# The mean of the residual as one more column of both products, its variance by ScalarE squares, gates on ScalarE

## The chip, the core and the metric

The kernel runs on one NeuronCore of a Trainium2 chip. The time is the device time of one launch in microseconds. Five engines run their own instruction streams in order and meet through semaphores: PE (TensorE; its weight loads are PEld), DVE (VectorE), ACT (ScalarE), POOL (GpSimd) and SP (SyncE, here for DMA issue only). ACT and POOL issue DMAs too, and such an issue holds up the instructions behind it on that engine.

## The reference, cut to what is computed

```python
x = x + gnn(layernorm(x), adj)          # x, adj: 128 graphs of 128 tokens x 128 features / x 128
x = x + moe(layernorm(x))

def gnn(x, adj):
    deg = adj.sum(-1); deg = where(deg != 0, deg, 1.0)
    norm_adj = deg[:, :, None] ** -0.5 * adj * deg[:, None, :] ** -0.5
    h = (norm_adj + max(alpha, 1e-10) * eye) @ x
    return h @ W.T + b

def moe(x):                              # 8 experts, the best 2 per token, D = 128, H = 256
    xn = (x - mean(x)) / sqrt(var(x) + 1e-5) * gamma + beta
    logits = xn @ Wr + br
    w = softmax(top 2 of logits)
    y = sum over the 2 experts e of w_e * (gelu(xn @ W1[e] + b1[e]) @ W2[e] + b2[e])

layernorm(x) = (x - mean) / sqrt(var + 1e-5)
```

The layer norm ahead of each part has no scale of its own, so the mixture normalises twice; the kernel folds both of its norms into one scale per token, S2 = ((1 + eps) var + eps^2) ** -0.5.

## The kernel before

The 128 graphs go through the GNN in 64 **phases** k of D = 2 graphs, N = 4 phases are a **step** s of T = 8 graphs, S = 16 steps in all. Of a phase PE does: `project(k)` (L1044), UB = x^T V for each graph, where V holds the centred W^T (columns 0 to 127), 8 columns that give logits from the convolved part (up to XC = 136) and 8 that give the logits of x itself (up to UC = 144); `convolve(k-1)` (L1054), CB = (A + alpha deg I) u_s; and `transposes(k+1)` of x and the adjacency. ACT evacuates UB with a scale per token, r_d, to u_s (`evacuate_u`, L562), copies the 8 logit columns of x to xbe (L564), and evacuates x^T (L551). DVE adds the bias to x (`add_bias`, L689), forms the residual x1e = CB * deg^-0.5 + xbe with its 8 logit columns (`residual`, L702), adds alpha deg I to the transposed adjacency (`evacuate_aT`, L679), and takes the moments of the residual: `residual_stats` (bn_stats per graph, L714) and once per step `norm_stats` (eight bn_aggr, L722, and var, L727).

The scales come from POOL once per step: `degree_pow` raises pow_in (8 columns var + eps of the input, 8 columns deg) to -1/2 in one power (L421), then r_d = the product of both halves (L426) and alpha_deg = alpha * deg (L427); `norm_pow` (L433) makes S2 from var. DVE makes pow_in in `scale_inputs(s+1)` (L661 to L668) at the first phase of a step.

The mixture is routed by pairs of experts: L = 28 lists, one per pair. In the step's later phases DVE does `choose` (logits, the two best, gap = second minus first, the code of the pair, hot = one-hot of the pair), PE `rank` (L1069, how many tokens of the same pair stand ahead), DVE `rows` (place L797, row_f L806, row_no L813, the row of each token in its list), ACT `lean_of` (th = tanh, L570), DVE `gates` (L786 to L789, the two softmax weights into two columns of x1e), and `assign` (from L829, which tiles are now full and which list each of the next jobs reads). POOL's `scatter` (L445) then sends the 8 graphs' rows of x1e (128 tokens x 140 floats: residual, S2, both gates, token number) to the lists in HBM by eight indirect DMAs, five before the next `norm_pow` and three behind it.

A **job** is a tile of 256 tokens of one pair: SP fetches its rows (xj) and weights (wj); DVE scales it (`scale_job`, xs_j L907), PE transposes it (L1104), ACT copies it (x_f, L592), PE runs layer 1 (H, L1088), ACT the GELUs (h, L584), PE layer 2 (Y, L1116 and L1120), DVE combines both experts with the gates and the residual (o_part, o, `close_job`, L889 and L894), and POOL writes it out by indirect DMA (L452). 92 jobs run; a table `slots[k]` gives each phase from about a third of the program its one or two jobs, spread over neighbouring phases; the last jobs run after the phases.

What sets the order is the code itself: every engine runs one loop over k with its parts in the order written. In DVE's loop these are add_bias(k), close and scale of a job, residual(k-1), evacuate_aT(k+1), residual_stats(k-1), and at the phase of the step that each belongs to norm_stats, scale_inputs, choose, rows, gates, assign and the input's stats. In ACT's loop they are evacuate_u(k), evacuate_xT(k+1), the loads of x and adjacency three steps ahead (k % 4 == 1), lean_of (k % 4 == 2), the job's x_f and GELUs, and the degrees. At the start a wide product makes the expert weights with W folded in, from L635 on ACT and L1015 on DVE beside the first phases.

## Time and profile before

| | before |
|---|---|
| median of 3 runs | 645.33 us (643.64 to 646.12) |
| the profiled execution | 642.56 us, span 640.8 us |
| PE busy | 525.6 us, 82%, 3746 instructions |
| weight loads (PEld) busy | 484.5 us, 76% |
| DVE busy | 438.7 us, 68%, 2244 instructions |
| ACT busy | 295.8 us, 46%, 999 instructions |
| POOL busy | 400.0 us, 62%, 439 instructions |
| mean granted TensorE clock | 0.905 of full speed |

The shares are means over stages that differ: up to about 62 us inputs and expert weights are prepared, then only the GNN and the routing run, from about 176 us jobs run beside them, and from about 408 us jobs alone. A view by windows gives the busy time by stage; a view of waits gives, for each engine and line, which instruction of which engine ended its idle time; the timeline lists instructions in order, each with its start, its length and, in brackets, the idle time before it and what ended that.

### The profile page before, as it was taken

Reading aid. Unit: us, or ns where it says so; the run is one execution under the profiler, and the core shown is the slowest. Engines: PE = TensorE matmul, PEld = TensorE weight load, DVE = VectorE, ACT = ScalarE, POOL = GpSimd, SP = SyncE. Lnnn points to the kernel's source line nnn. Section 1 sums busy time; section 2 is a strip of 40 time slices with the busy share of each in tenths; the row PEclk is TensorE's granted clock in tenths of the full one; section 3 lists DMA queues with packets and bytes.
Section 4 is the critical chain, followed back from the end, with each engine's and each line's share of the span. In section 5 each row is a group of like instructions: output and inputs, shape, how many; then the busy total and the mean of one; then the engine's idle time right before and its main releaser. Section 6 shows DMA issues by size and latency. Waiting matters only on the chain. (4 is left out here: it accounts for less than half of the span.)

```text
span 640.8 us, 14881 instructions
## 1 busy us (share of the span) xinstructions
PE 525.6 (82%) x3746; PEld 484.5 (76%) x3746; DVE 438.7 (68%) x2244; ACT 295.8 (46%) x999; POOL 400.0 (62%) x439
## 2 busy tenths in 40 slices
PE   6676666666557897979798787899999999999993
PEld 5555555555447786969788776899999999999992
DVE  2698999999979688878887765354545545545451
ACT  2544434444324626446453333454555555545540
POOL 1624888888756377777677576755555455555553
PEclk8787777877777988889898998999999999999998
DMA  8639423333248637563644637788777676655200
GB/s 243 171 129 241 133 88 96 109 97 100 90 127 262 181 102 224 145 195 103 197 126 144 186 103 234 220 268 279 230 248 228 209 224 202 205 170 179 72 6 14
DMA packets 87341, 105.43 MB, mean 165 GB/s; under 512 B 13529, under 2 KB 65151, under 8 KB 87257
## 3 DMA queue, kind: packets, MB, share of 16 engines
q1 hardware_dynamic: 49056, 73.08, 38.7%
q0 software_dynamic: 9984, 17.61, 8.2%
q10 hardware_dynamic: 28216, 13.79, 8.0%
q8 instruction: 31, 0.51, 0.3%
q14 instruction: 54, 0.43, 0.2%
HBM read 78.22 MB, written 29.86 MB: 169 GB/s over the span
## 5 line engine op out<-in xcount | busy, mean ns | idle before, releaser
L452 POOL DMA_INDIRECT out_dram<-o,xj x184 | 181.7, 988 | 120.1 <-DVE o L894 78.2
L445 POOL DMA_INDIRECT pair_lists<-x1e,row_no x128 | 128.1, 1001 | 69.7 <-issue 69.0
L889 DVE SCALAR_TENSOR_TENSOR o_part<-Y,xj 128x128 f32<-128x128 f32 x184 | 56.0, 346 | 130.0 <-PE Y L1120 130.0
L1120 PEld LDWEIGHTS Y<-wj,h 128*128 128x128 f32 x1024 | 135.0, 206 | 4.2
L1120 PE MATMUL Y<-wj,h 128*128 128x128 f32 x1024 | 134.9, 289 | 0.0
L584 ACT ACTIVATE h<-H,wj 128x256 f32<-128x256 f32 x256 | 103.5, 474 | 24.8 <-PE H L1088 13.7
L562 ACT ACTIVATE u_s<-UB,r_d 128x136 f32<-128x136 f32 x128 | 40.7, 370 | 134.6 <-PE UB L1044 96.9
L1044 PE MATMUL UB<-V,xT 128*128 128x144 f32 x256 | 53.5, 339 | 16.4 <-ACT xT L551 16.4
L1088 PE MATMUL H<-x_f,wj 128*128 128x256 f32 x264 | 63.7, 385 | 0.0
L1054 PE MATMUL CB<-u_s,a2T 128*128 128x136 f32 x256 | 48.0, 316 | 16.8 <-DVE x1e L702 16.6
L1044 PEld LDWEIGHTS UB<-V,xT 128*128 128x128 f32 x256 | 42.0, 223 | 25.9 <-ACT xT L551 24.5
L592 ACT ACTIVATE x_hi<-X 128x256 fp32r<-128x256 f32 x59 | 22.7, 384 | 83.6 <-PE X L1104 83.6
L894 DVE SCALAR_TENSOR_TENSOR o<-Y,xj,o_part 128x128 f32<-128x128 f32 x184 | 56.1, 347 | 3.2
L421 POOL TENSOR_TENSOR pow_out<-pow_in,minus_half 128x16 f32<-128x16 f32 x16 | 47.1, 2943 | 15.2 <-DVE pow_in L668 14.9
L1054 PEld LDWEIGHTS CB<-u_s,a2T 128*128 128x128 f32 x256 | 40.9, 220 | 20.4 <-issue 19.7
L1120 PEld LDWEIGHTS Y<-W_sb,h 128*128 128x128 f32 x448 | 54.7, 192 | 0.7
L1120 PE MATMUL Y<-W_sb,h 128*128 128x128 f32 x448 | 54.5, 275 | 0.0
L1088 PEld LDWEIGHTS H<-x_f,wj 128*128 128x128 f32 x264 | 48.6, 194 | 5.5
L907 DVE TENSOR_TENSOR xs_j<-xj 128x256 f32<-128x256 f32 x92 | 38.3, 416 | 17.1 <-DMA xj<-pair_lists 17.1
L584 ACT ACTIVATE h<-H,b_sb 128x256 f32<-128x256 f32 x112 | 43.9, 476 | 10.6 <-PE H L1092 10.6
L1116 PE MATMUL Y<-wj,ones_bf 128*128 128x512 bf16 x64 | 25.5, 398 | 26.7 <-DVE o L894 26.1
L679 DVE SCALAR_TENSOR_TENSOR a2T<-ident,alpha_deg,TB 128x128 f32<-128x128 f32 x128 | 38.2, 339 | 7.1 <-POOL alpha_deg L427 3.8
(167 smaller groups left out, 1084.1 us busy)
## 6 DMA issues: line engine op xcount, KB each, us to landing
wj<-w_table SPq DMA_DIRECT2D x62, 417.0 KB, 4.1
wj<-w_table SPq DMA_DIRECT2D x66, 289.0 KB, 3.4
xj<-pair_lists SPq DMA_DIRECT2D x92, 140.0 KB, 3.0
xt<-in_x_dram ACTq DMA_DIRECT2D x26, 256.0 KB, 3.9
...
```

What stands on the lines that cost most here:

```text
L421: nc.gpsimd.tensor_tensor(pow_out[:, p], pow_in[:, :], minus_half[:, :], ALU.pow).then_inc(pow_out_ready, 1)
L445: nc.gpsimd.indirect_dma_start(out=lists[:, :], out_offset=bass.IndirectOffsetOnAxis(ap=row_no[:, p, t:t + 1], axis=0), in_=x1e[:, p, t, : ...
L452: nc.gpsimd.indirect_dma_start(out=out_rows, out_offset=bass.IndirectOffsetOnAxis(ap=xj[:, j % NX, i, TOK:TOK + 1].bitcast(U32), axis=0), ...
L562: nc.scalar.activation(u_s[:, k % 2, t, :], UB[:, 2 * P * t:2 * P * t + XC], ACT.Copy, scale=r_d[:, s % NR, g:g + 1])
L584: nc.scalar.activation(h[:, j % 2, i, c], H[i][:, c * Q:(c + 1) * Q], ACT.Gelu, bias=b1_of(j, i, c)).then_inc(gelu_done, 1)
L889: last = nc.vector.scalar_tensor_tensor(o_part[:, i, :], Y[:, 2 * P * i:2 * P * i + P], xj[:, m, i, GLO:GLO + 1], xj[:, m, i, 0:P], ALU.mu ...
L894: last = nc.vector.scalar_tensor_tensor(o[:, k, i, :], Y[:, 2 * P * i + P:2 * P * (i + 1)], xj[:, m, i, GHI:GHI + 1], o_part[:, i, :], ALU ...
L907: nc.vector.tensor_tensor(xs_j[:, j % 2], xj[:, k, :, 0:P], xj[:, k, :, S2:S2 + 1].broadcast_to([P, 2, P]), ALU.mult).then_inc(xs_ready, 1)
L1044: last = nc.tensor.matmul(UB[:, 2 * P * t:2 * P * t + UC], xT[:, k % 2, t * P:(t + 1) * P], V[:, :], start=True, stop=True)
L1054: last = nc.tensor.matmul(CB[:, 2 * P * t:2 * P * t + XC], a2T[:, k % 2, t * P:(t + 1) * P], u_s[:, k % 2, t, :], start=True, stop=True)
L1088: last = nc.tensor.matmul(bank, w1_of(j, i, 0, c), x_f[:, j % 2], start=True, stop=True)
L1120: last = nc.tensor.matmul(y[:, t, i, :], h[:, j % 2, i, c, t * P:(t + 1) * P], w2_of(j, i, c), start=False, stop=(i == 1 and t == 1 and c ...
```

## The change

The residual's mean is no longer taken by DVE. V, the second product's right side u_s, xbe and x1e get one more column, which carries minus the mean of a row through both products (ZC = 137 columns instead of 136, UC = 146 instead of 144); the column is the routing weights' side with -1/128 in each row, and b_mean adds the bias's part. So DVE's `residual` writes minus the mean of x1 into the S2 column. ACT's new `moments(k-1)` squares each graph's 128 columns with that column as bias and sums the squares; `variances` turns a step's eight sums into var2. DVE's residual_stats and norm_stats are gone.

The input's scale takes one power: pow_in's first half is now (var + eps) * deg, made by one DVE operation, so the power gives r_d itself, and POOL's product is gone; alpha_deg moves from POOL to ACT (`alpha_degrees`). The gates move from DVE to ACT: DVE makes lean = (first_low - 0.5) * gap in `choose`, ACT does tanh and both gate columns. DVE's lower, upper and sign go; the pair's code is now (64 + i)(64 + j). The row number is written as an integer by the reduction itself, without the cast.

```diff
     FAR = 1 << 19
     XC = P + E
-    UC = XC + E
-    ROW = UC - 4
+    MC = E + 1
+    ZC = P + MC
+    UC = ZC + MC
+    ROW = XC + 4
     S2, GLO, GHI, TOK = XC, XC + 1, XC + 2, XC + 3
     B1 = 2 * C * P
...
                 pool.wait_ge(pow_in_ready, s + 1)
                 if s >= NR:
                     pool.wait_ge(x1_ready, N * (s - NR + 1))
+                    pool.wait_ge(u_ready, N * (s - NR + 1))
                 nc.gpsimd.tensor_tensor(pow_out[:, p], pow_in[:, :], minus_half[:, :], ALU.pow).then_inc(pow_out_ready, 1)
-                if s >= NR:
-                    pool.wait_ge(u_ready, N * (s - NR + 1))
-                    pool.wait_ge(a2T_ready, N * (s - NR + 1))
-                pool.wait_ge(pow_out_ready, s + 1)
-                nc.gpsimd.tensor_tensor(r_d[:, p], pow_out[:, p, 0:T], pow_out[:, p, T:2 * T], ALU.mult)
-                nc.gpsimd.tensor_scalar(alpha_deg[:, p], pow_in[:, T:2 * T], alpha_eff[:, :], None, ALU.mult) \
-                    .then_inc(scales_ready, 1)
 
             def norm_pow(s):
...
                 act.wait_ge(u_ps, k + 1)
-                act.wait_ge(scales_ready, s + 1)
+                act.wait_ge(pow_out_ready, s + 1)
                 if k >= 2:
                     act.wait_ge(c_ps, k - 1)
                     act.wait_ge(x1_ready, k - 1)
                 for t in range(D):
                     g = D * (k % N) + t
-                    nc.scalar.activation(u_s[:, k % 2, t, :], UB[:, 2 * P * t:2 * P * t + XC], ACT.Copy,
-                                         scale=r_d[:, s % NR, g:g + 1])
-                nc.scalar.activation(xbe[:, k % 2, :, P:XC], per_graph(UB, XC, UC), ACT.Copy).then_inc(u_ready, 1)
-
-            def lean_of(s):
-                act.wait_ge(gap_ready, s + 1)
+                    nc.scalar.activation(u_s[:, k % 2, t, :], UB[:, 2 * P * t:2 * P * t + ZC], ACT.Copy,
+                                         scale=pow_out[:, s % NR, g:g + 1])
+                nc.scalar.activation(xbe[:, k % 2, :, P:ZC], per_graph(UB, ZC, UC), ACT.Identity, bias=b_mean[:, :]) \
+                    .then_inc(u_ready, 1)
+
+            def alpha_degrees(s):
+                act.wait_ge(pow_in_ready, s + 1)
+                if s == 0:
+                    act.wait_ge(alpha_ready, 1)
+                if s >= NR:
+                    act.wait_ge(a2T_ready, N * (s - NR + 1))
+                nc.scalar.activation(alpha_deg[:, s % NR], pow_in[:, T:2 * T], ACT.Copy, scale=alpha_eff[:, :]) \
+                    .then_inc(alpha_deg_ready, 1)
+
+            def moments(k):
+
+                s = k // N
+                act.wait_ge(x1_ready, k + 1)
+                if k >= 1:
+                    act.wait_ge(x1_sq_ready, k)
+                if s >= 1 and k % N == 0:
+                    act.wait_ge(var2_ready, s)
+                for t in range(D):
+                    g = D * (k % N) + t
+                    last = nc.scalar.activation(squares[:, t, :], x1e[:, s % NR, g, 0:P], ACT.Square,
+                                                bias=x1e[:, s % NR, g, S2:S2 + 1], accum_out=x1_sq[:, g:g + 1])
+                last.then_inc(x1_sq_ready, 1)
+
+            def variances(s):
+                act.wait_ge(x1_sq_ready, N * (s + 1))
                 if s >= 1:
-                    act.wait_ge(lean_ready, s)
-                nc.scalar.activation(th[:, :], gap[:, :], ACT.Tanh, scale=-0.5).then_inc(th_ready, 1)
+                    act.wait_ge(s2_ready, s)
+                nc.scalar.activation(var2[:, :], x1_sq[:, :], ACT.Copy, scale=(1.0 + EPS) / P, bias=EPS * EPS) \
+                    .then_inc(var2_ready, 1)
+
+            def gates(s):
+                p = s % NR
+                act.wait_ge(lean_ready, s + 1)
+                if s >= 1:
+                    act.wait_ge(gates_ready, s)
+                nc.scalar.activation(th[:, :], lean[:, :], ACT.Tanh, scale=-1.0).then_inc(th_ready, 1)
+                act.wait_ge(th_ready, s + 1)
+                if s >= NR:
+                    act.wait_ge(rows_sent[p], 16 * T * (s // NR))
+                nc.scalar.activation(x1e[:, p, :, GLO], th[:, :], ACT.Copy, scale=0.5, bias=0.5)
+                nc.scalar.activation(x1e[:, p, :, GHI], th[:, :], ACT.Copy, scale=-0.5, bias=0.5).then_inc(gates_ready, 1)
 
             def gelus(j):
                 for i in range(2):
...
+                if 0 <= k - 1 < KP:
+                    moments(k - 1)
+                if k % N == 0 and k >= N:
+                    variances(k // N - 1)
+                if k % N == 1 and k // N + 1 < S and k >= N:
+                    alpha_degrees(k // N + 1)
                 if k % N == 2 and k >= 6:
-                    lean_of((k - 6) // N)
+                    gates((k - 6) // N)
                 for j in slots[k]:
                     job_slot(j)
                 if k < 2:
...
             def evacuate_aT(k):
                 s = k // N
-                dve.wait_ge(scales_ready, s + 1)
+                dve.wait_ge(alpha_deg_ready, s + 1)
                 dve.wait_ge(xT_ready, k + 1)
                 if k >= 2:
                     dve.wait_ge(c_ps, k - 1)
...
-
-            def residual_stats(k):
-                s = k // N
-                dve.wait_ge(x1_ready, k + 1)
-                if s >= 1 and k % N == 0:
-                    dve.wait_ge(x1_mv_ready, s)
-                for t in range(D):
-                    g = D * (k % N) + t
-                    last = nc.vector.bn_stats(x1_stats[:, g, :], x1e[:, s % NR, g, 0:P])
-                last.then_inc(x1_stats_ready, 1)
-
-            def norm_stats(s):
-                dve.wait_ge(x1_stats_ready, N * (s + 1))
-                if s >= 1:
-                    dve.wait_ge(var2_ready, s)
-                for t in range(T):
-                    last = nc.vector.bn_aggr(x1_mv[:, t, :], x1_stats[:, t, :])
-                last.then_inc(x1_mv_ready, 1)
-                dve.wait_ge(x1_mv_ready, s + 1)
-                if s >= 1:
-                    dve.wait_ge(s2_ready, s)
-                nc.vector.tensor_scalar(var2[:, :], x1_mv[:, :, 1], 1.0 + EPS, EPS * EPS, ALU.mult, ALU.add) \
-                    .then_inc(var2_ready, 1)
 
             def choose(s):
                 p = s % NR
...
                     dve.wait_ge(code_ready, s)
-                    dve.wait_ge(sign_ready, s)
-                nc.vector.tensor_tensor(lower[:, :], top_i[:, :, 0], top_i[:, :, 1], ALU.min)
-                nc.vector.tensor_tensor(upper[:, :], top_i[:, :, 0], top_i[:, :, 1], ALU.max)
+                nc.vector.tensor_scalar(second[:, :], top_i[:, :, 1], 64.0, None, ALU.add)
                 nc.vector.tensor_tensor(first_low[:, :], top_i[:, :, 0], top_i[:, :, 1], ALU.is_lt).then_inc(order_ready, 1)
                 dve.wait_ge(order_ready, s + 1)
                 if s >= 1:
                     dve.wait_ge(hot_ready, s)
-                nc.vector.scalar_tensor_tensor(code[:, :], lower[:, :], float(E), upper[:, :], ALU.mult, ALU.add) \
+                    dve.wait_ge(th_ready, s)
+                nc.vector.scalar_tensor_tensor(code[:, :], top_i[:, :, 0], 64.0, second[:, :], ALU.add, ALU.mult) \
                     .then_inc(code_ready, 1)
-                if s >= 1:
-                    dve.wait_ge(lean_ready, s)
-                nc.vector.tensor_scalar(sign[:, :], first_low[:, :], 2.0, -1.0, ALU.mult, ALU.add).then_inc(sign_ready, 1)
+                nc.vector.scalar_tensor_tensor(lean[:, :], first_low[:, :], -0.5, gap[:, :], ALU.add, ALU.mult).then_inc(lean_ready, 1)
...
                 nc.vector.tensor_tensor(hot[:, :, :], codes[:, None, :].broadcast_to([P, T, L]),
                                         code[:, :, None].broadcast_to([P, T, L]), ALU.is_equal).then_inc(hot_ready, 1)
 
-            def gates(s):
-                p = s % NR
-                dve.wait_ge(th_ready, s + 1)
-                dve.wait_ge(sign_ready, s + 1)
-                if s >= 1:
-                    dve.wait_ge(gates_ready, s)
-                nc.vector.tensor_tensor(lean[:, :], th[:, :], sign[:, :], ALU.mult).then_inc(lean_ready, 1)
-                dve.wait_ge(lean_ready, s + 1)
...
-                    dve.wait_ge(row_no_ready, s)
-                nc.vector.reduce_sum(row_f[:, :], place[:, :, :], AX.X).then_inc(row_f_ready, 1)
+                if s >= NR:
+                    dve.wait_ge(rows_sent[p], 16 * T * (s // NR))
+                with nc.allow_low_precision("row numbers below 2 ** 24 are whole in fp32, and kept whole"):
+                    nc.vector.reduce_sum(row_no[:, p], place[:, :, :], AX.X).then_inc(row_no_ready, 1)
                 if s == S - 1:
                     dve.wait_ge(run_ready, S)
                     nc.vector.tensor_copy(ends[0:1, 0, :], run[0:1, :]).then_inc(ends_ready, 1)
-                dve.wait_ge(row_f_ready, s + 1)
-                if s >= NR:
-                    dve.wait_ge(rows_sent[p], 16 * T * (s // NR))
-                nc.vector.tensor_copy(row_no[:, p], row_f[:, :]).then_inc(row_no_ready, 1)
                 if s == S - 1:
                     dve.wait_ge(ends_ready, 1)
...
                 for j in early:
                     tail_of(j + 1)
-                if 0 <= k - 1 < KP:
-                    residual_stats(k - 1)
-                if k % N == 0 and k >= N:
-                    norm_stats(k // N - 1)
                 if k < 2:
                     stats(1, k)
```

On POOL, one step in the stage without jobs, first of the kernel before: the power and the two products behind it, five scatters of the step, S2 (x1e from var) and the token numbers of the next one, and the last three scatters.

```order
L421 TENSOR_TENSOR pow_out<-pow_in,minus_half 128x16
L426 TENSOR_TENSOR r_d<-pow_out 128x8
L427 TENSOR_SCALAR alpha_deg<-pow_in,alpha_eff 128x8
L445 DMA pair_lists<-x1e,row_no 466176x140 x5
L433 TENSOR_TENSOR x1e<-var,minus_half 128x8
L434 IOTA x1e 128x8
L445 DMA pair_lists<-x1e,row_no 466176x140 x3
```

The same place of the changed kernel:

```order
L422 TENSOR_TENSOR pow_out<-pow_in,minus_half 128x16
L439 DMA pair_lists<-x1e,row_no 466176x140 x5
L427 TENSOR_TENSOR x1e<-var,minus_half 128x8
L428 IOTA x1e 128x8
L439 DMA pair_lists<-x1e,row_no 466176x140 x3
L422 TENSOR_TENSOR pow_out<-pow_in,minus_half 128x16
```

The two operations between the power and the first scatter have left POOL; nothing else there is in another order.

On ACT, in the stage with jobs, the end of a phase with loads (k % 4 == 1) and the next phase, first of the kernel before (u_s, xbe and xT are the evacuations, xt and at the loads, x_f and h the job's copy and GELUs):

```order
L533 DMA xt<-in_x_dram 128x4x128
L534 DMA at<-in_adj_dram 128x4x128
L592 ACTIVATE x_f<-X 128x256
L584 ACTIVATE h<-H,wj 128x256 x4
L562 ACTIVATE u_s<-UB,r_d 128x136 x2
L564 ACTIVATE xbe<-UB 128x2x8
L551 ACTIVATE xT<-TB 128x256
L570 ACTIVATE th<-gap 128x8
L592 ACTIVATE x_f<-X 128x256
L584 ACTIVATE h<-H,wj 128x256 x4
```

The same place of the changed kernel (squares are `moments`, th and the two x1e the gates):

```order
L527 DMA at<-in_adj_dram 128x4x128
L579 ACTIVATE squares,x_sq<-x1e 128x128 x2
L566 ACTIVATE alpha_deg<-pow_in,alpha_eff 128x8
L622 ACTIVATE x_f<-X 128x256
L614 ACTIVATE h<-H,wj 128x256 x4
L555 ACTIVATE u_s<-UB,pow_out 128x137 x2
L557 ACTIVATE xbe<-UB,b_mean 128x2x9
L544 ACTIVATE xT<-TB 128x256
L579 ACTIVATE squares,x_sq<-x1e 128x128 x2
L595 ACTIVATE th<-lean 128x8
L599 ACTIVATE x1e<-th 128x8
L600 ACTIVATE x1e<-th 128x8
```

The squares of a phase stand ahead of the job's x_f and h in every phase, alpha_deg once per step behind the loads, and the two gate columns behind th.

On DVE, in the phase of a step in which rows and assign stand, from place to the assignment, first of the kernel before:

```order
L797 TENSOR_TENSOR place<-RB,hot 128x224
L802 COPY run<-RB 128x28
L806 TENSOR_REDUCE row_f<-place 128x8
L813 CAST row_no<-row_f 128x8
L786 TENSOR_TENSOR lean<-th,sign 128x8
L788 TENSOR_SCALAR x1e<-lean 128x8
L789 TENSOR_SCALAR x1e<-lean 128x8
L829 SCALAR_TENSOR_TENSOR pend_i<-run,done 128x28
L834 TENSOR_SCALAR tiles_i<-pend_i 128x28
```

The same place of the changed kernel:

```order
L802 TENSOR_TENSOR place<-RB,hot 128x224
L807 COPY run<-RB 128x28
L812 TENSOR_REDUCE row_no<-place 128x8
L831 SCALAR_TENSOR_TENSOR pend_i<-run,done 128x28
L836 TENSOR_SCALAR tiles_i<-pend_i 128x28
```

The cast of the row numbers and the three operations of the gates are no longer between the reduction and the assignment.

## Rows read from the trace of the kernel before

**Rows 1.** Windows: stretch, length, busy PE, PEld, DVE, ACT, POOL, PEclk, DMA, GB/s.

```profile
62.00:176.00 114.00, 70.03 (x399) 58.13 (x400) 104.56 (x664) 46.54 (x227) 93.94 (x92) 0.80 0.35 101
...
204.00:370.00 166.00, 143.66 (x981) 133.08 (x981) 135.16 (x747) 80.28 (x279) 115.13 (x115) 0.93 0.55 162
...
408.00:641.00 233.00, 221.58 (x1870) 216.64 (x1869) 114.09 (x364) 116.82 (x299) 125.01 (x127) 0.99 0.59 183
```

**Rows 2.** Waits: total us, count, longest; POOL in 62:176, then PE in 176:408.

```profile
POOL pair_lists L445 <- issue: 18.6, 57, 0.6
...
PE Y L1116 <- DVE o L894: 26.1, 8, 4.2
```

**Rows 3.** Timeline of POOL around one power: start, length, instruction, [idle before it].

```profile
67.98 2.94 POOL L421 TENSOR_TENSOR pow_out<-pow_in,minus_half 128x16 f32<-128x16 f32 x1
...
71.28 0.33 POOL L427 TENSOR_SCALAR alpha_deg<-pow_in,alpha_eff 128x8 f32<-128x8 f32 x1
...
72.21 1.27 POOL L445 DMA_INDIRECT pair_lists<-x1e,row_no  x1 [0.61 <-issue]
```

**Rows 4.** Timeline of POOL and PE where they wait, first scatter of step 0.

```profile
43.90 1.67 POOL L433 TENSOR_TENSOR x1e<-var,minus_half 128x8 f32<-128x8 f32 x1 [12.16 <-DVE var L727]
...
55.90 1.24 POOL L445 DMA_INDIRECT pair_lists<-x1e,row_no  x1 [6.79 <-issue]
...
177.94 1.68 POOL L433 TENSOR_TENSOR x1e<-var,minus_half 128x8 f32<-128x8 f32 x1 [2.22 <-DVE var L727]
...
196.88 1.25 PE L1054 MATMUL CB<-u_s,a2T 128*128 128x136 f32 x4 [3.43 <-DVE x1e L702]
```

**Rows 5.** Groups by form: line, operation, count, busy us, mean ns, idle before.

```profile
L714 DVE BATCH_NORM_STATS2 x_stats<-x1e 128x6 f32<-128x128 f32 x128 | 30.6, 280 | 0.1
...
L722 DVE BATCH_NORM_AGGREGATE x_mv<-x_stats 128x2 f32<-128x6 f32 x128 | 10.3, 153 | 0.5
...
L544 ACT ACTIVATE unused<-at 128x128 f32<-128x128 f32 x128 | 37.7, 302 | 2.2 <-issue 1.8 <-DMA at<-in_adj_dram 0.4
...
L544 ACT ACTIVATION_READ_ACCUMULATOR unused<-at 128x1 f32 x128 | 24.9, 195 | 0.0
...
L562 ACT ACTIVATE u_s<-UB,r_d 128x136 f32<-128x136 f32 x128 | 40.7, 370 | 134.6 <-PE UB L1044 96.9 <-DVE x1e L702 24.9 <-issue 4.9
```

**Rows 6.** Timeline: the last w_sb of DVE's at the start.

```profile
40.47 0.69 DVE L1015 TENSOR_TENSOR w_sb<-Y,w_sb 128x512 fp32r<-128x512 f32 x1 [0.21 <-ACT w_sb L640]
```

**Rows 7.** Timeline of DVE from the row numbers to the assignment.

```profile
304.68 0.39 DVE L806 TENSOR_REDUCE row_f<-place 128x8 f32<-128x224 f32 x1
305.10 0.17 DVE L813 CAST row_no<-row_f 128x8 uint32<-128x8 f32 x1
...
305.56 0.18 DVE L829 SCALAR_TENSOR_TENSOR pend_i<-run,done 128x28 int32<-128x28 f32 x1
```

**Rows 8.** Timeline of ACT and PE around x_f, the GELUs and layer 1.

```profile
240.28 0.38 ACT L592 ACTIVATE x_f<-X 128x256 f32<-128x256 f32 x1 [3.60 <-issue]
...
241.65 1.89 PE L1088 MATMUL H<-x_f,wj 128*128 128x256 f32 x8
...
289.73 1.70 ACT L584 ACTIVATE h<-H,wj 128x256 f32<-128x256 f32 x4 [0.43 <-PE H L1088]
...
294.00 1.89 PE L1088 MATMUL H<-x_f,wj 128*128 128x256 f32 x8
```

**Rows 9.** Timeline of PE behind two waits, and layer 2 at full clock.

```profile
283.42 0.38 PE L1116 MATMUL Y<-wj,ones_bf 128*128 128x512 bf16 x1 [4.18 <-DVE o L894]
...
283.64 3.51 PE L1120 MATMUL Y<-wj,h 128*128 128x128 f32 x16
...
290.61 1.95 PE L1120 MATMUL Y<-wj,h 128*128 128x128 f32 x16
...
407.66 0.44 PE L1104 MATMUL X<-ident,xs_j 128*128 128x128 f32 x2 [2.27 <-DVE xs_j L907]
...
407.94 1.89 PE L1088 MATMUL H<-x_f,wj 128*128 128x256 f32 x8
```

75 lines of the change are left out of this document (39 added, 36 removed).

## The prediction

> **What bounds the kernel now.** I read the busy time by stage first, then the waits by engine, then the order of time around the waits. In 62 to 176 us DVE is busy 104.56 of 114 us, PE 70.03, ACT 46.54; POOL shows 93.94 [rows 1]. DVE looks like the bound, but the waits say otherwise: in this stage POOL's scatters wait only for "issue", 18.6 us in 57 pieces of at most 0.6 us [rows 2]. One step of POOL is eight scatters, the power for the second norm, the power for the scales, then the product r_d and alpha_deg; its first scatter in one step stands at 55.90 [rows 4], in the next at 72.21 [rows 3], a period of 16.3 us, and in the stage POOL has no wait for another engine of any size [rows 2]. POOL and DVE are nearly level there, POOL a hair ahead, so a DVE saving alone buys nothing in this stage. In 204 to 370 us PE is busiest (143.66 of 166) and from 408 us it is full at clock 0.99 [rows 1]. What PE loses between is one wait per step: the second layer waits for DVE's o, 26.1 us in 8 pieces in 176 to 408 [rows 2], because DVE does the row numbers, the gates and the assignment of tiles right before that o. After 408 us nothing is touched; a gain must be made before and is then kept whole.
>
> **The change part by part.**
>
> *POOL's step (C).* r_d and alpha_deg leave POOL. The power ends at 67.98 + 2.94 = 70.92, alpha_deg at 71.28 + 0.33 = 71.61 [rows 3]: 0.69 us a step goes. From the scatter at 55.90 (step 0) [rows 4] to the end of the stage there are seven periods: 7 x 0.69 = **-4.8 us**. Upper bound: if the 0.61 us of issue before the next scatter [rows 3] now passes beside the power, 7 x 1.1 = -7.7. Lower bound: 0, if the row numbers come late; choice, rank and row numbers follow the norm's power while POOL does three scatters and the second power, and by the order of time both end about together. I take the value between because that chain loses two small operations too.
>
> *DVE and ACT where DVE paces (B, D).* Per phase DVE drops a pair of bn_stats (30.6 us / 64 = 0.48), per step eight bn_aggr (10.3 / 16 = 0.64) [rows 5]. ACT gets two Squares per phase. No row shows Square with an operand per partition as bias: from below it is L544's copy with a sum, 302 ns, from above L562's scaled copy, 370 ns, each pair with one read of the accumulator, 195 ns, that shows [rows 5]; 0.7 to 0.95 us per pair, I take 0.8. The Trainium skill (ScalarE: Activation LUTs, What ACT_TABLE_LOAD costs) says that each such operand adds about 93 ns; by it a Square is an estimated 395 ns, a pair 0.98 us, and term A below 0.5 us larger. No row here separates that operand.
> B: the norm's power of step 0 starts at 43.90 after a wait for DVE, the first scatter at 55.90 [rows 4]. Between the residual and the choice DVE loses two pairs and the aggregates, 0.96 + 0.64 = 1.6, while ACT's variance comes about 0.5 earlier than DVE's did: choice, rank and first scatter some **-1.5 us**, bounds 0 and -2.
> D: in 170 to 202 us DVE has the assignment but PE is not full; POOL waits 2.22 us for the variance at 177.94, PE 3.43 us for DVE's x1e at 196.88 [rows 4]. DVE loses two pairs and the aggregates (1.6) and the row cast and gates (0.46, below) before the first; ACT's squares put 0.4 back: -1.6. The second loses a pair (0.48) and 0.46 more: **-2.6 us** in all, bounds -1.2 and -4.
>
> *The start (A).* ACT runs densely through the wide product of the weights, and DVE's last w_sb at 40.47 waits for ACT's half [rows 6]. Three pairs of squares and alpha_deg of step 1 now stand before it: 3 x 0.8 + 0.3 = 2.7. Against that the first u_s no longer waits for r_d and alpha_deg (0.5), and DVE has two more one-column operations (0.2): **+2.4 us**, bounds 0 (hidden behind PE's products) and +3.
>
> *PE's wait once per step (E).* From the reduce at 304.68 to the first operation of the assignment at 305.56 DVE takes 0.88 us; the cast row ends the reduce's share at 305.10, 0.42 after its start [rows 7]. Cast and gates go: 0.46 us from rank to o. Seven steps have such a wait (26.1 in eight pieces, one of them a remainder [rows 2]): -3.2. Dropping bn_stats shortens it only where DVE is later than PE's rank; in two steps DVE waits for fetched rows instead, there -0.6 each, and the last steps' variance by ACT -0.4: **-4.8 us**, bounds -2 and -7.
>
> *ACT's queue in front of the GELUs (F).* The squares of pair k-1 wait for DVE's residual, and behind them stand the copy x_f and the GELUs of the job. In an ordinary phase the GELUs end at 289.73 + 1.70 = 291.43 and PE's next first layer starts at 294.00 [rows 8], so 0.8 to 1.3 us later is covered. Where ACT also issues loads it is not: x_f waits 3.60 us for issue, starts at 240.28, and PE starts at 241.65 [rows 8]; squares and alpha_deg add 1.1 there. Two such phases: +1.5. The 137th and two more columns of the products add 0.013 us a phase to PE, +0.3 in 24 phases. **+1.8 us**, bounds +0.5 and +6. The gates on ACT have 3 us of PE's own wait over them. One table load stands in ACT's order before and after, so Square costs none.
>
> Sum: 2.4 - 1.5 - 4.8 - 2.6 - 4.8 + 1.8 = -9.5 us. The profiled execution took 642.56 us (span 640.80 and 1.76 around it), so it would take 633.1; it lay 2.8 us below the median of 645.33, and I carry the difference over: **635.8 us**.
>
> **The rivals.**
>
> 1. *PE's clock holds after the waits.* After the wait of 4.18 us the sixteen second-layer products take 3.51 us; after 2.27 us at 407.66 the first-layer ones take their usual 1.89 [rows 9]. At full clock the former take 1.95 [rows 9], so each long wait costs 1.56 us more, the engine at 1.2 GHz for a while. The seven waits are 26.1 / 7 = 3.7 us on the mean; if E brings them all below some 2.3 us, 7 x 1.56 = 10.9 us come back as well: 624.9. For it: 2.27 us left the clock up [rows 9]. Against it: 0.5 to 1.1 us off 3.7 leaves about 3. The Trainium skill (TensorE: Matmul & The Clock Gate, Why this matters for your kernels) warns of idle gaps between bursts for this reason; the trace agrees (4.18 us dropped it, 2.27 us did not).
>
> 2. *POOL waits for row numbers or gates instead.* The chain named in C ends level with POOL's power, and the gates now come from ACT, behind squares that wait for DVE. If either is 0.7 us late in each step, C is 0, and with later scatters the fetched rows are later and E falls to about -3: 645.33 - 3 = 642 us, no change that can be told. For it: the level finish. Against: ACT is idle over half of this stage [rows 1].
>
> 3. *ACT becomes the bound of the mixed stage: slower.* ACT's queue is in order; squares, variance, alpha_deg and gates are 4 x 0.8 + 0.2 + 0.3 + 0.6 = 4.3 us a step, and each waits for DVE. It decides from the point at which residual + squares + x_f + the first half of the GELUs end after PE's next first layer: the cover is 2.6 us [rows 8]. If DVE's residual comes later than that in most of the 24 phases from 204 us on, the squares' 0.8 us lie on PE's path each time: +19, 635.8 + 19 = 655 us. Against it: DVE gets 3 us a step lighter, and the one phase in which it is late is the one in which PE waits for it anyhow.
>
> **How the numbers follow.** Forecast 0.60, rival 1 0.13, rival 2 0.15, rival 3 0.12. A measurement of this kernel can tell about 0.5% from no change (3.2 us), so faster is below 642.1: 0.60 + 0.13 = 0.73; the same is rival 2, 0.15; slower is rival 3, 0.12. Range: from rival 1's time less its last us, 624, to rival 2's with the upper bounds of A and F, 645; left out are rival 3 and a few parts of the tails. The forecast's own range by the bounds is 629 to 641.
>
> **What would show it.** Right: POOL's first scatters some 15.6 us apart in 72 to 170 us, still waiting for nothing but issue; the last w_sb near 43 us; the second layer's waits for o near 3 us each, followed by slow products; DVE under 0.8 busy in the second stage and the time unchanged by it. Wrong: scatters waiting for gates or row numbers (rival 2), first-layer products waiting for h or x_f in most phases (rival 3), full clock right after the waits (rival 1). The sum is wrong if a pair of squares takes far over 1 us, or if the odd width of 137 slows PE or DVE by more than its column.

## The result, and the profile after

The changed kernel takes 624.57 us (median of 4 runs, 623.29 to 625.80), the kernel before 644.73 us in the same measurements (643.64 to 646.12): a ratio of 0.9686, 95% interval 0.9657 to 0.9715. It is 20 us faster where 9.5 were forecast: the direction was right, the size half of what came.

The windows of the changed kernel that answer to [rows 1], with the same columns (stretch, length, busy time of PE, PEld, DVE, ACT and POOL, granted clock, DMA share, GB/s):

```profile
62.00:176.00 114.00, 72.76 (x426) 62.48 (x427) 94.36 (x574) 76.52 (x381) 95.01 (x84) 0.82 0.46 119
204.00:370.00 166.00, 145.47 (x1022) 132.68 (x1020) 122.69 (x646) 102.91 (x404) 119.72 (x114) 0.97 0.57 166
408.00:623.00 215.00, 203.26 (x1721) 198.90 (x1718) 105.19 (x335) 107.15 (x274) 112.79 (x115) 0.98 0.58 177
```

A window of fixed times holds more of the work in the faster kernel. In 62 to 176 us DVE is no longer near full (104.56 before, 94.36 now) and POOL is the busiest; in 204 to 370 us PE's clock is 0.97 instead of 0.93. To see where the time went, equal work has to be compared. S2, POOL's first power for each step, is a good marker: it stands once per step. Timeline rows of POOL's S2, of the changed kernel for steps 0, 1, 8 and 9 (start, length, instruction, idle before it and what ended that), then of the kernel before for steps 1 and 9; those of before for steps 0 and 8 are in [rows 4]:

```profile
46.43 1.67 POOL L427 TENSOR_TENSOR x1e<-var,minus_half 128x8 f32<-128x8 f32 x1 [15.48 <-ACT var L587]
62.38 1.69 POOL L427 TENSOR_TENSOR x1e<-var,minus_half 128x8 f32<-128x8 f32 x1
...
168.52 1.68 POOL L427 TENSOR_TENSOR x1e<-var,minus_half 128x8 f32<-128x8 f32 x1 [2.35 <-ACT var L587]
192.85 1.68 POOL L427 TENSOR_TENSOR x1e<-var,minus_half 128x8 f32<-128x8 f32 x1 [2.50 <-ACT var L587]
```

```profile
62.43 1.69 POOL L433 TENSOR_TENSOR x1e<-var,minus_half 128x8 f32<-128x8 f32 x1
...
201.49 1.68 POOL L433 TENSOR_TENSOR x1e<-var,minus_half 128x8 f32<-128x8 f32 x1 [2.87 <-DVE var L727]
```

| stretch of equal work | before | after | difference | forecast |
|---|---|---|---|---|
| start to S2 of step 0 | 43.90 | 46.43 | +2.5 | A +2.4 |
| S2 of step 0 to step 1 | 18.53 | 15.95 | -2.6 | B -1.5 |
| step 1 to step 8, seven periods | 115.51 | 106.14 | -9.4 | C -4.8 |
| step 8 to step 9 | 23.55 | 24.33 | +0.8 | D -2.6 |
| step 9 to the end of the span | 439.31 | 429.65 | -9.7 | E and F -3.0 |
| span | 640.8 | 622.5 | -18.3 | -9.5 |

So two stretches carry the excess: the stage without jobs (C) and the stage with jobs (E and F). D did not come, which cancels some of it.

The stage with jobs. The waits of PE in 180 to 376 us of the changed kernel (total us, count, longest), which answer to PE's row in [rows 2]:

```profile
PE Y L1117 <- DVE o L896: 19.5, 7, 3.5
...
PE H L1089 <- ACT h L614: 0.9, 3, 0.3
PE X L1105 <- ACT x_f L622: 0.9, 2, 0.5
```

The wait for o fell from 26.1 to 19.5 us, 6.6 less. PE's clock behind that wait changed too. Timeline of PE in the changed kernel, three of the seven places: the first product behind the wait, and the second layer after it (compare [rows 9]; where the profile cut the group of sixteen, the count says so):

```profile
216.11 0.59 PE L1117 MATMUL Y<-wj,ones_bf 128*128 128x512 bf16 x1 [3.02 <-DVE o L896]
216.49 3.29 PE L1121 MATMUL Y<-wj,h 128*128 128x128 f32 x16
...
271.14 0.38 PE L1117 MATMUL Y<-wj,ones_bf 128*128 128x512 bf16 x1 [2.30 <-DVE o L896]
271.35 1.83 PE L1121 MATMUL Y<-wj,h 128*128 128x128 f32 x15
...
348.03 0.38 PE L1117 MATMUL Y<-wj,ones_bf 128*128 128x512 bf16 x1 [2.49 <-DVE o L896]
348.24 2.92 PE L1121 MATMUL Y<-wj,h 128*128 128x128 f32 x16
```

After 3.02 us of standing idle sixteen products take 3.29 us, after 2.30 us fifteen take 1.83: the clock stayed at 2.4 GHz (granted clock 1.00 from 264.80 to 290.37 us). That is so in three of the seven steps (waits of 2.93, 2.30 and 2.25 us), in none before: 3 x 1.56 = 4.7 us. In the other four steps the sixteen products take 2.85 to 3.31 us; summed over all seven places they take 23.9 us before and 18.2 after, 5.7 less.

The price of the squares, from the groups by form (columns as in [rows 5]):

```profile
L579 ACT ACTIVATE squares<-x1e 128x128 f32<-128x128 f32 x128 | 50.3, 396 | 98.3 <-DVE x1e L745 68.6 <-issue 15.5 <-PE TB L1036 14.2
L579 ACT ACTIVATION_READ_ACCUMULATOR squares<-x1e 128x1 f32 x128 | 24.5, 191 | 0.0
```

A Square with a bias per partition takes 396 ns, above both rows that bounded it (302 and 370), but it overlaps its neighbours: in the rows of one phase a pair with its reads lies between 264.41 and 265.29, 0.88 us where 0.8 was taken. The Trainium skill (ScalarE: Activation LUTs, What ACT_TABLE_LOAD costs) adds some 93 ns for such an operand, which gave an estimate of 395 ns; the trace agrees (396).

### The profile page after: what moved, and what is told of

Same layout as the page of the kernel before. It is cut to its first block and busy times, and to the rows that moved or that the text cites. A ratio compares the mean times of both kernels' runs of the same rounds, so it can differ in the third digit from the quotient of the medians.

```text
span 622.5 us, 14852 instructions
## 1 busy us (share of the span) xinstructions
PE 521.4 (84%) x3746; PEld 481.5 (77%) x3746; DVE 394.9 (63%) x1895; ACT 353.6 (57%) x1319; POOL 389.4 (63%) x407
## 5 line engine op out<-in xcount | busy, mean ns | idle before, releaser
L439 POOL DMA_INDIRECT pair_lists<-x1e,row_no x128 | 125.8, 983 | 66.0 <-DVE row_no L812 32.0
L1121 PEld LDWEIGHTS Y<-wj,h 128*128 128x128 f32 x1024 | 129.0, 198 | 4.6
L1121 PE MATMUL Y<-wj,h 128*128 128x128 f32 x1024 | 129.2, 281 | 0.0
L614 ACT ACTIVATE h<-H,wj 128x256 f32<-128x256 f32 x256 | 100.9, 474 | 13.7 <-PE H L1093 10.3
L579 ACT ACTIVATE squares<-x1e 128x128 f32<-128x128 f32 x128 | 50.3, 396 | 98.3 <-DVE x1e L745 68.6
L1045 PE MATMUL UB<-V,xT 128*128 128x146 f32 x256 | 55.6, 348 | 24.3 <-ACT xT L544 23.7
L1055 PE MATMUL CB<-u_s,a2T 128*128 128x137 f32 x256 | 48.8, 320 | 7.4 <-DVE x1e L745 7.3
L722 DVE SCALAR_TENSOR_TENSOR a2T<-ident,alpha_deg,TB 128x128 f32<-128x128 f32 x128 | 38.5, 341 | 18.8 <-issue 15.7
L1055 PEld LDWEIGHTS CB<-u_s,a2T 128*128 128x128 f32 x256 | 43.0, 228 | 8.7 <-issue 8.6
L555 ACT ACTIVATE u_s<-UB,pow_out 128x137 f32<-128x137 f32 x128 | 40.6, 371 | 11.0 <-PE UB L1045 8.2
```

Source lines behind the costliest of these rows:

```text
L439: nc.gpsimd.indirect_dma_start(out=lists[:, :], out_offset=bass.IndirectOffsetOnAxis(ap=row_no[:, p, t:t + 1], axis=0), in_=x1e[:, p, t, : ...
L555: nc.scalar.activation(u_s[:, k % 2, t, :], UB[:, 2 * P * t:2 * P * t + ZC], ACT.Copy, scale=pow_out[:, s % NR, g:g + 1])
L579: last = nc.scalar.activation(squares[:, t, :], x1e[:, s % NR, g, 0:P], ACT.Square, bias=x1e[:, s % NR, g, S2:S2 + 1], accum_out=x1_sq[:, ...
L614: nc.scalar.activation(h[:, j % 2, i, c], H[i][:, c * Q:(c + 1) * Q], ACT.Gelu, bias=b1_of(j, i, c)).then_inc(gelu_done, 1)
L1045: last = nc.tensor.matmul(UB[:, 2 * P * t:2 * P * t + UC], xT[:, k % 2, t * P:(t + 1) * P], V[:, :], start=True, stop=True)
L1055: last = nc.tensor.matmul(CB[:, 2 * P * t:2 * P * t + ZC], a2T[:, k % 2, t * P:(t + 1) * P], u_s[:, k % 2, t, :], start=True, stop=True)
```

## The experiments

Each kernel was timed beside the kernel before, which took 644.73 us in the measurements of the changed kernel and 644.16, 643.19 and 642.00 us in the three later series; differences between series are therefore given by the ratios to it as well.

First the three parts, one at a time: POOL's part (the two small operations leave POOL), the gates' part (gates, sign and cast leave DVE) and the moments' part (squares on ACT).

**POOL's part alone, on the kernel before.**

```diff
-                nc.gpsimd.tensor_tensor(r_d[:, p], pow_out[:, p, 0:T], pow_out[:, p, T:2 * T], ALU.mult)
-                nc.gpsimd.tensor_scalar(alpha_deg[:, p], pow_in[:, T:2 * T], alpha_eff[:, :], None, ALU.mult) \
-                    .then_inc(scales_ready, 1)
...
+                nc.scalar.activation(alpha_deg[:, s % NR], pow_in[:, T:2 * T], ACT.Copy, scale=alpha_eff[:, :]) \
+                    .then_inc(alpha_deg_ready, 1)
...
+                nc.vector.scalar_tensor_tensor(pow_in[:, 0:T], x_mv[:, :, 1], EPS, pow_in[:, T:2 * T], ALU.add, ALU.mult) \
+                    .then_inc(pow_in_ready, 1)
```

> The kernel before with POOL's part of the change alone: one power gives r_d, alpha_deg is made by ACT; moments and gates stay on DVE. Theory: the two small operations cost POOL 1.35 us a step with the pause and the slow first scatter behind them (16.2 us from S2 to S2 before, 14.8 after the change), and in 62 to 176 us POOL sets the pace, so this part alone brings nearly the whole of that stage: S2 to S2 near 14.9 us, 7 x 1.3 = 9 us, 636 us. Rival: DVE, busy 104.56 of 114 us there (14.9 us of a period of 16.2), takes over at once; S2 to S2 stays at 15.5 us or more, POOL waits for DVE's row numbers, and the time falls by 2 to 5 us only, to 640 to 643.

Measured: 643.21 us, ratio to the kernel before 0.9981 (0.9957 to 1.0006): nothing. The period from S2 to S2 is 16.46 us. POOL has the two operations less and simply waits. Timeline of that kernel, the last gate column of DVE and the first scatter of the step:

```profile
101.82 0.17 DVE L799 TENSOR_SCALAR x1e<-lean 128x8 f32<-128x8 f32 x1
...
102.77 1.22 POOL L438 DMA_INDIRECT pair_lists<-x1e,row_no  x1 [1.45 <-issue]
```

and the same two instructions of the kernel before:

```profile
103.70 0.17 DVE L789 TENSOR_SCALAR x1e<-lean 128x8 f32<-128x8 f32 x1
...
104.65 1.27 POOL L445 DMA_INDIRECT pair_lists<-x1e,row_no  x1 [0.61 <-issue]
```

The scatter starts 0.78 us after the gates' end in both (101.99 to 102.77, 103.87 to 104.65), whatever POOL did before it, and so it does in each of steps 1 to 15 of both. So the 0.61 us "issue" of [rows 3] was no pause of POOL's: it was the wait for DVE's gates, which the view does not name. (The row numbers end at a nearly constant distance too, 1.17 us ahead; that they are not what the scatter waits for shows below, where the gates come early from ACT and it starts 0.29 us behind the row numbers.) The rival was right that another wait takes over at once, though its row numbers were the wrong one and the time lies a little above its 640 to 643; the theory that POOL paced this stage fell.

**POOL's part taken back, from the changed kernel.** The same lines the other way round.

> The changed kernel with POOL's part taken back: r_d and alpha_deg on POOL again, moments and gates stay on ACT. Theory (POOL paces 62 to 176 us): S2 to S2 is 16.2 us again, the whole stage's 9.4 us are lost, the stage with jobs keeps its gain: 624.6 + 9.4 = 634 us. Rival (the stage's gain came from a lighter DVE): S2 to S2 stays near 15 us and the time within 2 us of 624.6.

Measured: 634.28 us, 9.7 more than the changed kernel (10.0 by the ratios 0.9841 and 0.9686). The total is what the theory said, but not its parts: the period is 15.81 us, not 16.2, the seven periods lose 6.1 us where 9.4 were expected, and the stage from step 9 on, which was to keep its gain, loses 3.3. So the same part is worth nothing alone and 9.7 us when the other two are there. In the trace the scatter now follows POOL's own work:

```profile
108.53 0.60 POOL L428 TENSOR_SCALAR alpha_deg<-pow_in,alpha_eff 128x8 f32<-128x8 f32 x1
...
109.31 1.09 POOL L446 DMA_INDIRECT pair_lists<-x1e,row_no  x1 [0.19 <-issue]
```

The row numbers were there 1.46 us earlier (the reduction ended at 107.85). That gives POOL's own length with the two operations: 15.8 us. (The profiled run of this kernel was 5 us above its median; the excess lies ahead of the second S2, so only the period and the stage with jobs are read from it.)

**The gates taken back.**

```diff
-                nc.scalar.activation(x1e[:, p, :, GLO], th[:, :], ACT.Copy, scale=0.5, bias=0.5)
-                nc.scalar.activation(x1e[:, p, :, GHI], th[:, :], ACT.Copy, scale=-0.5, bias=0.5).then_inc(gates_ready, 1)
...
+                nc.vector.tensor_tensor(lean[:, :], th[:, :], sign[:, :], ALU.mult).then_inc(lean_ready, 1)
+                dve.wait_ge(lean_ready, s + 1)
+                nc.vector.tensor_scalar(x1e[:, p, :, GLO], lean[:, :], 0.5, 0.5, ALU.mult, ALU.add)
+                nc.vector.tensor_scalar(x1e[:, p, :, GHI], lean[:, :], -0.5, 0.5, ALU.mult, ALU.add).then_inc(gates_ready, 1)
...
+                nc.vector.tensor_copy(row_no[:, p], row_f[:, :]).then_inc(row_no_ready, 1)
```

> The changed kernel with the gates, the sign and the cast of the row numbers back on DVE. Theory: before the change POOL's first scatter of a step started 0.78 us after DVE's gate columns (103.87 to 104.65), not after POOL's own work, so the gates stand in the loop from S2 over choice, rank and gates to the next S2; back on DVE they lengthen it by about 0.7 us where POOL now has no slack (S2 to S2 15.3 to 15.6 instead of 14.8, +4 us), and PE's wait for o by 0.46 us in six steps, whose clock then falls again (+2.8 and up to +4.7): 630 to 636 us. Rival: the gates are worth only their 0.46 us where PE waits for o, +3 us: 627 to 628 us, S2 to S2 unchanged.

Measured: 638.56 us, 14.0 more (15.9 by the ratios), over the upper end of what was expected: the seven periods lose 5.0 us, and the stage from step 9 on 8.7. The period is 15.71 us, and again the first scatter stands 0.78 us behind the gates (103.47 to 104.25):

```profile
103.30 0.17 DVE L807 TENSOR_SCALAR x1e<-lean 128x8 f32<-128x8 f32 x1
...
104.25 1.22 POOL L443 DMA_INDIRECT pair_lists<-x1e,row_no  x1 [1.30 <-issue]
```

With jobs the wait for o is 20.8 us in 6 pieces, 3.47 on the mean, and the clock fell behind all of them (the windows from row numbers to row numbers show 0.88 to 0.94, the changed kernel 0.93 to 1.00):

```profile
PE Y L1134 <- DVE o L912: 20.8, 6, 3.7
```

**The moments taken back.** bn_stats per graph, bn_aggr and the variance on DVE, no squares on ACT.

```diff
-                if 0 <= k - 1 < KP:
-                    moments(k - 1)
-                if k % N == 0 and k >= N:
-                    variances(k // N - 1)
...
+                if 0 <= k - 1 < KP:
+                    residual_stats(k - 1)
+                if k % N == 0 and k >= N:
+                    norm_stats(k // N - 1)
```

> The changed kernel with the moments of x1 back on DVE (bn_stats per graph, bn_aggr and variance per step), the rest as changed; ACT makes no squares. Theory: the loop from S2 over choice, rank and row numbers to the next S2 runs through DVE, which gets 4 x 0.48 + 0.64 = 2.6 us a step back; from 62 to 176 us DVE paces again instead of POOL, S2 to S2 15.5 to 16.2 us, +5 to +9; with jobs the wait for o is a few tenths longer and its clock falls in each step, +4, the squares on ACT are gone, -2: 632 to 636 us. Rival: gates and POOL's part alone are the gain; S2 to S2 stays below 15 us and the time between 622 and 627 us.

Measured: 633.21 us, 8.6 more, as the theory said (12.9 by the ratios 0.9886 and 0.9686, so the size is less sure than the period). The period is 16.15 us, nearly that of before; the start is 3 us shorter (S2 of step 0 at 43.30), the stage with jobs 3.3 longer. POOL now waits for DVE at two places: at the first scatter for the row numbers (8.1 us in 7 pieces in 62 to 176 us) and where S2 needs the variance (4.8 us in 5):

```profile
100.61 0.39 DVE L810 TENSOR_REDUCE row_no<-place 128x8 uint32<-128x224 f32 x1
...
101.29 1.03 POOL L439 DMA_INDIRECT pair_lists<-x1e,row_no  x1 [0.70 <-DVE row_no L810]
...
107.83 1.68 POOL L427 TENSOR_TENSOR x1e<-var,minus_half 128x8 f32<-128x8 f32 x1 [0.32 <-DVE var L745]
```

The scatter starts 0.29 us behind the row numbers (101.00 to 101.29), 0.28 to 0.31 in all sixteen steps, with the gates there 3 us and more earlier.

The four together, with the period S2 to S2 (steps 1 to 7) and the time from S2 of step 9 to the end of the span:

| kernel | period | step 9 to end | median | ratio to before |
|---|---|---|---|---|
| before | 16.22 | 439.3 | 644.7 | 1 |
| POOL's part alone | 16.46 | 441.8 | 643.2 | 0.9981 |
| all but POOL's part | 15.81 | 432.9 | 634.3 | 0.9841 |
| all but the gates | 15.71 | 438.3 | 638.6 | 0.9932 |
| all but the moments | 16.15 | 433.0 | 633.2 | 0.9886 |
| the whole change | 14.81 | 429.7 | 624.6 | 0.9686 |

Each part undone alone brings the period back to 15.7 to 16.2: three limits lie nearly level there, and only the three parts together pass below them all. The losses of the three undone parts, 9.7 + 14.0 + 8.6 = 32.3 us (38.7 by the ratios), are far more than the 20 of the whole, which is the mark of it. The gates and the moments were not run alone.

The next two are on the wait for o and the clock behind it.

**The input statistics one phase later.** Four bn_stats (0.86 us) stand on DVE between the assignment and o.

```diff
-                if k % N >= 2 and k // N + 2 < S:
-                    stats(k // N + 2, k % N - 2)
+                if k % N == 3 and k // N + 2 < S:
+                    stats(k // N + 2, 0)
+                    stats(k // N + 2, 1)
```

> The changed kernel with the first half of the input statistics (four bn_stats, 0.86 us, which stand between the assignment and the o that PE waits for) moved one phase later on DVE. Theory: PE's wait for o once per step is 0.86 us shorter (2.3 to 3.5 us now), about 6 x 0.86 = 5.2 us, and the four second layers that still run at half clock behind that wait run at full clock, 4 x 1.56 = 6.2 us: 613 to 615 us. Rival: the work only moves, PE waits for o or x_f in the next phase instead and the clock falls there: 622 to 625 us.

Measured: 618.52 us (615.53 to 619.80), 6.0 less; the forecast 613 to 615 was missed by the median, and only the profiled run came near it. In that run the waits are 2.24 us or less in the six steps, the clock is 1.00 in each, and ACT is the next that PE waits for. Timeline of PE at the longest of them, and the waits in 180 to 376 us:

```profile
212.39 0.38 PE L1118 MATMUL Y<-wj,ones_bf 128*128 128x512 bf16 x1 [2.24 <-DVE o L896]
212.60 1.61 PE L1122 MATMUL Y<-wj,h 128*128 128x128 f32 x13
```

```profile
PE Y L1118 <- DVE o L896: 14.4, 7, 3.5
PE X L1106 <- ACT x_f L622: 3.0, 5, 0.9
...
PE H L1090 <- ACT h L614: 1.6, 5, 0.3
```

Against the changed kernel the wait for o falls by 5.1 us, those for x_f and h rise from 1.8 to 4.6: half of the gain goes back to ACT's queue, in which the squares stand ahead of x_f.

**PE filled.** Twelve products of no use, written where nothing reads them, ahead of the second layer that waits for o; before them PE waits until DVE has read the ranks that stand beside that place.

```diff
                     layer1(j)
+                if fill:
+                    pe.wait_ge(run_ready, step + 1)
+                    pe.wait_ge(place_ready, step + 1)
+                for _ in range(fill):
+                    nc.tensor.matmul(RB[:, 3 * P:4 * P], ident[:, :], ident[:, :], start=True, stop=True)
```

> The changed kernel with twelve products of no use (128x128 on the identity, some 1.5 us) between layer 1 and the layer 2 that waits for o, once per step. Theory: the second layer's 3.5 us instead of 1.95 behind these waits is PE's clock after standing idle; with PE busy for most of the wait it stays at full clock: four slow steps x 1.56 = 6.2 us less, 618 us, with o no earlier. Rival: the products are slow there for another reason (weights that arrive late, a port); then the second layers stay at 3.5 us and the time at 624.6 or up to 2 us more.

Measured: 621.53 us, 3.0 less. The second layer takes 1.95 us in every filled step with o no earlier:

```profile
295.78 0.61 PE L1134 MATMUL RB<-ident 128*128 128x128 f32 x4
296.73 0.38 PE L1117 MATMUL Y<-wj,ones_bf 128*128 128x512 bf16 x1 [0.34 <-DVE o L896]
296.94 1.95 PE L1121 MATMUL Y<-wj,h 128*128 128x128 f32 x16
```

From the start of place to the end of o this step takes 6.20 us, in the changed kernel 6.23. That shows that the slow second layers are the clock after standing idle and not late weights. The gain is half of the 6.2 expected. From place of step 9 (209.76 us in the changed kernel, 211.42 here) to that of step 15 (366.55 and 363.97) it is 4.2 us, near what the three steps there give that had been slow (4.7 at 1.56 each; 3.2 by their own sixteen products); 1.7 us had been lost ahead of step 9, where no product was added, and 1.5 us are lost again in the last step, which is not filled: 25.24 us at clock 0.86 instead of 23.72 at 0.93. The filling was also longer than planned, 2.84 us and not some 1.5 (24 records for the twelve products):

```profile
242.07 2.84 PE L1134 MATMUL RB<-ident 128*128 128x128 f32 x24
```

In four of the six filled steps it ended after o, and layer 2 started 0.37 to 0.49 us behind o instead of 0.15: 1.0 us in all.

**ACT's queue: the squares behind the job.**

```diff
-                if 0 <= k - 1 < KP:
+                busy = len(slots[k]) > 0
+                if 0 <= k - 1 < KP and not busy:
                     moments(k - 1)
...
                 for j in slots[k]:
                     job_slot(j)
+                if 0 <= k - 1 < KP and busy:
+                    moments(k - 1)
+                if k % N == 0 and k >= N and busy:
+                    variances(k // N - 1)
```

> The changed kernel with ACT's squares and variance behind the job's copy and GELUs instead of ahead of them, in phases that have a job. Theory: the squares ahead of x_f cost PE its waits for x_f and h (0.3 to 0.5 us each, about 2.5 us in all between 190 and 370 us), and they go: 622 us. Rival: the variance and with it S2, choice and o come later, PE waits longer for o: 625 to 630 us.

Measured: 631.42 us (628.16 to 635.55), 6.9 more; the rival was right, and its 630 a little low. The waits for x_f are gone from the trace, but from S2 of step 8 to that of step 9 it takes 27.0 us instead of 24.3, and the waits for o are 3.0 to 3.5 us again in four of six steps. The squares' place ahead of x_f costs PE little and buys an early variance.

**Both moves.**

> The changed kernel with both moves: input statistics one phase later on DVE, squares behind the job on ACT. Theory: with the wait for o at 1.5 to 2.2 us the next wait was ACT's (x_f and h, 0.3 to 0.9 us each, about 4 us between 180 and 360 us); taking both away adds up: 618.5 - 3 = 615 us, clock 1.00 from the third step with jobs on. Rival: the later variance makes o later and gives the 3 us back: 618 us or more.

Measured: 622.55 us, 4.0 more than with the statistics alone: the rival, for the same reason.

**Both moves, filled.**

> Both moves, and eight products of no use per step (about 1 us) ahead of the second layer that waits for o, sixteen ahead of the one after the last assignment. Theory: the clock holds already with the moves in all steps but the last, whose wait is 3.5 us; only that one gains, 1.6 us: 613 to 614 us. Rival: the products delay layer 2 in steps whose wait is shorter than they are: 615 us or more.

Measured: 618.43 us, 4.1 less than without the products. The theory that only the last step would gain was wrong: with the squares behind the job the waits were 2.2 to 2.8 us and the clock had fallen in five of six steps (windows at 0.93 and 0.94, here 1.00). In the last step the sixteen products held the clock too, but PE then waited 3.29 us for fetched rows: no gain.

**The statistics moved, and PE filled.**

> The changed kernel with the input statistics one phase later, squares left ahead of the job, and eight products of no use ahead of the second layer that waits for o, from the third step with jobs on. Theory: with the move alone the waits are 1.5 to 2.2 us and the clock held in the run that was profiled, but its other runs lay 3 us higher, so it falls in some; filled it holds in all: 615 us, with a narrower spread. Rival: 618.5 as with the move alone, or more, where the eight products (1 us) end after o.

Measured: 616.79 us (616.05 to 619.02), 0.9610 of the kernel before (0.9582 to 0.9639). That is 1.7 us below the move alone (618.52), but by the ratios, 0.9610 and 0.9614, the two are the same: no gain from the products is shown. Most steps kept the clock without them, and the eight products took 1.95 us, not 1.

**The start too.** As the last, and the first three phases' squares behind the wide product on ACT.

> As the filled kernel, with the squares of the first three phases moved behind the wide product of the weights on ACT. Theory: the change made ACT reach the wide product 2.0 us later (31.75 to 33.77) and the first S2 2.5 us later (43.90 to 46.43); six squares (3.5 us on ACT with their sums) leave that stretch, of which 1.8 us stand again before the first S2: 0.5 to 1.5 us less, about 614 us. Rival: the wide product waits for PE there, and the time stays at that of the filled kernel.

Measured: 616.69 us, 0.9598 (0.9571 to 0.9624): within noise the same time. In the trace S2 of step 0 stands at 44.78 instead of 46.12, so the start is 1.3 us shorter; the lead is 2.8 us at step 9 and 0.3 at step 15, so it is lost among the jobs. By the ratios (0.9598 and 0.9686) this kernel is 0.9% below the changed one, and it is 4% below the one before.

## Why the prediction was right or wrong

**The start (A) was right.** The wide product begins 2.02 us later (33.77) and the last w_sb 3.16 us (43.63), S2 of step 0 2.53 us; +2.4 was forecast. With the moments taken back S2 of step 0 stands at 43.30, so the squares are what it costs. (A slip of the forecast that its sum does not need: three pairs at 0.98 instead of 0.8 us make A 0.54 us larger, not below 0.5.)

```profile
33.77 2.00 ACT L674 ACTIVATE h<-W_raw,small_cols 128x2048 f32<-128x2048 f32 x1
```

```profile
43.63 0.69 DVE L1016 TENSOR_TENSOR w_sb<-Y,w_sb 128x512 fp32r<-128x512 f32 x1 [0.48 <-ACT w_sb L679]
```

**B was too small,** -2.6 where -1.5 with a bound of -2 was given. Timeline rows of DVE's place of step 0 before, and of place and the first scatter after; the first scatter before stands in [rows 4]:

```profile
52.44 0.39 DVE L797 TENSOR_TENSOR place<-RB,hot 128x224 f32<-128x224 f32 x1 [0.61 <-PE RB L1073]
```

```profile
54.28 0.38 DVE L802 TENSOR_TENSOR place<-RB,hot 128x224 f32<-128x224 f32 x1
...
55.81 1.48 POOL L439 DMA_INDIRECT pair_lists<-x1e,row_no  x1 [4.77 <-DVE row_no L812]
```

From S2 to place it is 7.85 us instead of 8.54: the moments that left DVE gave 0.7 (with them taken back it is 8.60), half of what was booked. From place to the scatter it is 1.53 instead of 3.46, 1.9 less. The gates and the cast, which the forecast had booked under E alone, are 0.6 of that: the last operand is ready 1.38 us after the start of place before (gates, 53.82) and 0.81 after (row numbers, 55.09). The other 1.3 lie between that operand and the scatter, 2.08 us before and 0.73 after, in this first step alone; it is 4.15 with POOL's part taken back and 0.94 with that part alone, so it goes with POOL's two operations, and why is not shown.

**C is the step that failed.** It read the stage as POOL's, "a hair ahead" of DVE, and took 0.69 us a step, the time of two operations. The period fell by 1.41, and the scatters lie some 14.8 us apart where 15.6 was forecast. The reading rested on the 0.61 us that the view put down to issue; it was the wait for DVE's gate columns (0.78 us behind their end, three kernels). In truth a loop closed there: S2, choice, rank, row numbers, gates, scatter, next S2. From the end of S2 to the end of the gates it took 7.3 us (96.54 to 103.87, step 3), which no saving on POOL shortens; to the row numbers of the changed kernel it takes 6.6 (93.74 to 100.38). POOL's own work was 15.8 us of the 16.2, next in line. The sentence "a DVE saving alone buys nothing" came out nearly so (0.4 us a step), but a POOL saving alone bought nothing either, which the forecast did not see. A step's gain adds up from 0.69 us for the two operations, 0.42 for the wait (0.61 to 0.19) and 0.24 for the first scatter, which got shorter (1.27 to 1.03). The upper bound of 7.7 us was exceeded by the last of these, which the forecast did not have (the two terms that the bound names, 0.69 and 0.61, make 1.30 a step, not 1.1; the first two here gave 1.11). The scatter's length goes with what DVE does as it starts: before, it started while DVE added the bias to x (104.55 to 104.96, below), now ahead of that addition (101.07). The second rival, POOL waiting for gates, had named the mechanism and the wrong kernel: it was the state before.

```profile
97.60 2.94 POOL L422 TENSOR_TENSOR pow_out<-pow_in,minus_half 128x16 f32<-128x16 f32 x1
...
99.99 0.39 DVE L812 TENSOR_REDUCE row_no<-place 128x8 uint32<-128x224 f32 x1
...
100.73 1.03 POOL L439 DMA_INDIRECT pair_lists<-x1e,row_no  x1 [0.19 <-issue]
...
101.07 0.41 DVE L732 TENSOR_TENSOR xbe<-xt,bias_bc 128x256 f32<-128x256 f32 x1
```

```profile
104.55 0.41 DVE L689 TENSOR_TENSOR xbe<-xt,bias_bc 128x256 f32<-128x256 f32 x1
...
104.65 1.27 POOL L445 DMA_INDIRECT pair_lists<-x1e,row_no  x1 [0.61 <-issue]
```

After the change the power ends at 100.54 and the scatter starts 0.19 later, with the row numbers done at 100.38: POOL and the loop are level, and POOL paces. (In steps 4 and 7 the scatter stands 0.78 us behind ACT's gates, less than 0.1 us later than POOL alone would have it.)

**D did not come** (+0.8 where -2.6 was forecast). The variance still ends POOL's wait at step 8 (2.35 us against 2.22 in [rows 4]), now from ACT, and PE's wait for x1e is as long as it was (3.47 us against 3.43). With the input statistics one phase later it took 22.08 us from S2 of step 8 to that of step 9 instead of 24.33, so DVE's queue is still one of the things that set this stretch. The granted clock in 176 to 204 us was 0.66 before and 0.71 after. What took the forecast gain stays open.

**E was right in its mechanism and mis-sized.** Waits of some 3 us followed by slow products had been forecast, and four of the seven are that. The wait for o lost 6.6 us against 4.8 forecast for all of E. The larger error is that the first rival was priced as all or nothing. Its mechanism came in three of seven steps, 4.7 us: the waits landed at 2.25 to 3.50 us, and below 3 us the clock fell or held from case to case. A forecast with waits in such a range has to carry a share of that price as its own term. The Trainium skill (TensorE: Matmul & The Clock Gate, Why this matters for your kernels) warns of such gaps. The filled kernel agrees: with PE busy through the wait the sixteen products took 1.95 us in every filled step.

**F fits, as a remainder:** -6.6 and -4.7 leave +1.6 of the -9.7 us from step 9 on, against +1.8 (+2.6, if the clock is taken as the 5.7 us of the sixteen products); the waits for x_f and h that stand in the trace are 1.8 us, where there were none before. Its own sum had two phases at 1.1 us as 1.5, where they make 2.2. The third rival, ACT as the bound, did not come: behind the squares PE waits at most 0.5 us for x_f.

So the sum was 9 us short: 4.6 in C, 4.7 in the clock, 1.8 in the wait for o and 1.1 in B, less 3.4 in D. That 624.57 us lie beside the first rival's 624.9 is chance: its clock came back in three of seven steps, and what came too large in C and in the wait for o made up for the rest.
